# Eight slots for tap products, a norm moved to group 10, and the experts' turns written out without the wait at their end

**Profiler page.** The page is one execution under the profiler, slowest core; times in us unless marked ns, Lnnn a source line. Parts: engine busy times, 40 slices in busy tenths (PEclk is TensorE's granted clock), DMA queues, the critical chain, the costliest instruction groups (busy, mean ns, idle before and its releaser), DMA issues. The chain is left out here.

```text
span 1626.4 us, 19955 instructions
## 1 busy us (share of the span) xinstructions
PE 1331.3 (82%) x7105; PEld 785.5 (48%) x7148; DVE 1041.1 (64%) x1582; ACT 823.2 (51%) x1149; POOL 611.0 (38%) x479
## 2 busy tenths in 40 slices
PE   4265686888687788785888998888899999999996
PEld 1021232344234334454534345332368888888886
DVE  2387996899599999227383643725577555455546
ACT  3567757855774563214574774866542222222221
POOL 3188788578767766111000000001123232232233
PEclk8577787999798899897999999999999999999998
DMA  5043442333243332000000000000041322222111
GB/s 174 32 156 110 159 148 91 126 130 127 79 143 118 125 130 89 0 21 1 1 1 3 1 1 2 1 2 30 3 139 40 112 86 92 84 93 62 60 61 56
DMA packets 67457, 117.42 MB, mean 72 GB/s; under 512 B 7713, under 2 KB 17185, under 8 KB 67361
## 3 DMA queue, kind: packets, MB, share of 16 engines
q1 hardware_dynamic: 67360, 116.19, 21.5%
HBM read 109.61 MB, written 6.55 MB: 71 GB/s over the span
## 5 line engine op out<-in xcount | busy, mean ns | idle before, releaser
L1292 ACT ACTIVATE probs<-banks 128x1024 f32<-128x1024 f32 (+3 forms) x320 | 268.7, 894 | 140.8 <-PE banks L1563 76.2
L551 DVE TENSOR_TENSOR_SCAN h<-decay,h_last,banks 128x512 f32<-128x512 f32 x256 | 325.0, 1270 | 1.4 <-ACT decay L312 0.9
L223 POOL TENSOR_TENSOR h<-h,c_rep 128x1024 f32<-128x1024 f32 x128 | 302.2, 2361 | 51.8 <-DVE h L551 43.8
L709 PE MATMUL banks<-du,pick 128*128 128x512 f32 x256 | 153.7, 625 | 109.1 <-DVE h L551 84.8
L1725 POOL TENSOR_TENSOR e_h_lo<-e_hid,e_h_hi 128x512 fp32r<-128x512 f32 x96 | 124.2, 1294 | 296.8 <-ACT e_h_hi L1752 296.8
L312 ACT ACTIVATE decay<-decay,a_rep 128x512 f32<-128x512 f32 x256 | 177.2, 716 | 101.9 <-DMA decay<-step_sizes 100.9
L1745 ACT ACTIVATE e_silu<-banks 128x512 f32<-128x512 f32 x96 | 57.3, 597 | 294.5 <-PE banks L1898 294.5
L541 DVE TENSOR_TENSOR banks<-banks,b_rep 128x512 f32<-128x512 f32 x256 | 173.7, 679 | 44.9 <-PE banks L709 44.0
L1787 DVE TENSOR_TENSOR e_gu<-e_silu,banks 128x512 f32<-128x512 f32 x96 | 66.0, 687 | 172.0 <-PE banks L1898 168.7
L1560 PE MATMUL banks<-qT,kT 128*128 128x512 bf16 (+3 forms) x597 | 157.5, 359 | 22.4 <-ACT probs L1292 15.1
L709 PEld LDWEIGHTS banks<-du,pick 128*128 128x128 f32 x256 | 53.7, 212 | 210.5 <-DVE h L551 156.5
(11 more groups left out here) (259 smaller groups left out, 2651.1 us busy)
## 6 DMA issues: line engine op xcount, KB each, us to landing
decay<-step_sizes SPq DMA_DIRECT2D x256, 256.0 KB
e_c_ring<-routing_weights SPq DMA_DIRECT2D x64, 192.0 KB, 2.9
e_c_ring<-routing_weights SPq DMA_DIRECT2D x64, 128.0 KB, 2.9
step_sizes<-v SPq DMA_DIRECT2D x4, 1024.0 KB, 5.0
e_c_ring<-routing_weights SPq DMA_DIRECT2D x64, 64.0 KB, 2.5
gu_raw<-in_gu_wT_dram SPq DMA_DIRECT2D x4, 768.0 KB, 4.8
e_gu_raw<-in_gu_wT_dram SPq DMA_DIRECT2D x4, 768.0 KB, 4.9
x_tok<-in_x_dram SPq DMA_DIRECT2D x4, 512.0 KB, 7.8
```

The source lines that it names most:

```text
L223: pool.tensor_tensor(h[:, Q % HELD, j:j + 2, :], h[:, Q % HELD, j:j + 2, :], c_rep[:, c % 2:c % 2 + 1, :].broadcast_to([P, 2, CHUNK]), ALU ...
L551: dve.tensor_tensor_scan(h[:, Q % HELD, j, :], decay[:, K % DECAYS, :], banks[:, U + K % 4, :], h_last[:, column(K)], ALU.mult, ALU.add).t ...
L709: pe.matmul(banks[:, U + K % 4, :], pick[:, j % 2, i, :], du[:, s, j // 2, :], start=True, stop=True).then_inc(s_uf, 1)
L1292: act.activation(probs[:, u % RING, 2 * hp:2 * hp + 2, off:], banks[:, 2 * (w % 2):2 * (w % 2) + 2, off:], ACT.Exp).then_inc(s_exp, 1)
```

**Starting point.**

| | before |
|---|---|
| time, median of 3 runs | 1626.46 us (1623.89 to 1626.49) |
| profiled execution: its own time, its span | 1628.18 us, 1626.4 us |
| busy PE | 1331.3 us (82%) |
| busy DVE | 1041.1 us (64%) |
| busy ACT | 823.2 us (51%) |
| busy POOL | 611.0 us (38%) |
| mean granted clock of TensorE | 0.914 |
| packets of the instruction queues q8 and q14 | 54 (0.88 MB), 43 (0.34 MB) |

**Reference program.**

```python
# state-space layer: causal convolution of 4 taps over each of 512 channels, then a scan
xc = conv_general_dilated(xc, conv_w, window_strides=(1,), padding=[(3, 0)],
                          feature_group_count=512)
xc = silu(xc + conv_b)
h = dA * h + (dt_t * u_t)[..., None] * B_t          # for every token, 512 x 16 states
y_t = sum(h * C_t, axis=-1) + D_param * u_t
y = y * silu(z)
# MLP (fwht is the Walsh-Hadamard transform)
x = layernorm(x + fwht(silu(x @ W1.T) * (x @ W3.T)) @ W2.T)
# experts: 32, with 96 hidden units each; c_e is the token's routing weight
for w_gu, w_d, c_e in experts:
    g, u = split(x @ w_gu.T)
    acc = acc + (silu(g) * u) @ w_d.T * c_e[:, None]
x = layernorm(x + acc)
```

**Patch.** Tap products of the chunks after the first go to the eight slots of `hid`, which the MLP uses at other times, so that ScalarE waits only for the addition eight products back; the first chunk keeps the two slots of `taps`. ScalarE's norm behind the MLP moves from group 5 to group 10 of the turn. The three later turns of the experts are written out in every engine's program, with the conditions decided ahead of time. TensorE's wait for the last addition at the end of a turn is dropped, and the first down product of a turn waits for it instead.

```diff
--- before.py
+++ after.py
@@ -161,6 +161,10 @@
         def rows_of(a):
             return a.rearrange("(s p) t -> p s t", p=P)
 
+        def tap_at(M):
+
+            return taps[:, M % 2, :] if M < EK * (TAPS - 1) else hid[:, M % HK, :]
+
         def tiles_of(k):
             return x_tok[:, k * CT:(k + 1) * CT, :]
 
@@ -250,7 +254,7 @@
                     pool.wait_ge(s_tap, M + 1)
                     if tap:
                         pool.wait_ge(s_conv, M)
-                    pool.tensor_tensor(cv[:, e, :], cv[:, e, :], taps[:, M % 2, :], ALU.add).then_inc(s_conv, 1)
+                    pool.tensor_tensor(cv[:, e, :], cv[:, e, :], tap_at(M), ALU.add).then_inc(s_conv, 1)
 
                 def root(k, layer):
                     n = k * 2 + layer
@@ -315,7 +319,8 @@
                     if k:
                         act.wait_ge(s_rstd, 2)
                         act.wait_ge(s_xnT, k * DK)
-                        act.wait_ge(s_conv, k * EK * (TAPS - 1))
+                        if k == 1:
+                            act.wait_ge(s_conv, EK * (TAPS - 1))
                     else:
                         act.wait_ge(s_x, 16)
                         act.wait_ge(s_rstd, 1)
@@ -341,11 +346,16 @@
                 def tap_products(k, e, tap):
                     M = (k * EK + e) * (TAPS - 1) + tap
                     act.wait_ge(s_cv0, k * EK + e + 1)
-                    if e == 0:
-                        act.wait_ge(s_xnT, (k + 1) * DK)
-                    if M >= 2:
-                        act.wait_ge(s_conv, M - 1)
-                    act.activation(taps[:, M % 2, :], x_hist[:, e, tap:tap + CHUNK], ACT.Copy, scale=conv[:, e, tap:tap + 1]).then_inc(s_tap, 1)
+                    if k == 0:
+                        if e == 0:
+                            act.wait_ge(s_xnT, DK)
+                        if M >= 2:
+                            act.wait_ge(s_conv, M - 1)
+                    else:
+                        if k >= 3 and e == 0:
+                            act.wait_ge(s_down, 4 * (k - 2))
+                        act.wait_ge(s_conv, max(M - HK + 1, EK * (TAPS - 1)))
+                    act.activation(tap_at(M), x_hist[:, e, tap:tap + CHUNK], ACT.Copy, scale=conv[:, e, tap:tap + 1]).then_inc(s_tap, 1)
 
                 def keep_history(k):
                     act.wait_ge(s_tap, (k + 1) * EK * (TAPS - 1))
@@ -478,7 +488,7 @@
                         if pre and u in TAP_SLOTS:
                             n = TAP_SLOTS.index(u)
                             tap_products(c + 1, n // 3, n % 3)
-                        if c >= 2 and u == 5:
+                        if c >= 2 and u == 10:
                             layer_norm(c - 2, 1, s_keep)
                         if post and u == 18:
                             layer_norm(c - 1, 0, s_x1)
@@ -1704,7 +1714,7 @@
                                 load_routing(r + 1, m + HELD - ITEMS)
 
                     turn(0, True)
-                    with sp.Fori(0, TURNS - 2) as r:
+                    for r in range(TURNS - 2):
                         turn(r + 1, True)
                     turn(TURNS - 1, False)
                     for c in range(CHUNKS):
@@ -1728,11 +1738,11 @@
                             if first and m == 4:
                                 rest_of_features(pool, CHUNKS - 1)
                             if not first and m > HALF + BLOCKS and m % BLOCKS == 1:
-                                with pool.If(r > TURNS - 2):
+                                if r > TURNS - 2:
                                     e_root((m - HALF) // BLOCKS - 1)
 
                     turn(0, True)
-                    with pool.Fori(0, TURNS - 1) as r:
+                    for r in range(TURNS - 1):
                         turn(r + 1, False)
                     e_root(CHUNKS - 1)
 
@@ -1755,7 +1765,7 @@
                             elif first:
                                 gate(r + 1, m + 2 - ITEMS)
                             else:
-                                with act.If(r < TURNS - 1):
+                                if r < TURNS - 1:
                                     gate(r + 1, m + 2 - ITEMS)
                             if first and m == LOGITS_AT:
                                 exponents(act, CHUNKS - 1)
@@ -1763,7 +1773,7 @@
                     for m in range(2):
                         gate(0, m, True)
                     turn(0, True)
-                    with act.Fori(0, TURNS - 1) as r:
+                    for r in range(TURNS - 1):
                         turn(r + 1, False)
 
                 @block.vector
@@ -1820,7 +1830,7 @@
                             elif first:
                                 multiply(r + 1, m + LAG - ITEMS)
                             else:
-                                with dve.If(r < TURNS - 1):
+                                if r < TURNS - 1:
                                     multiply(r + 1, m + LAG - ITEMS)
                             if first and m == 0:
                                 finish_rows(dve, "transpose", last - 1, 5)
@@ -1859,7 +1869,7 @@
 
                             c, at = (m - HALF) // BLOCKS, m % BLOCKS
                             if not first and c > at and at < 2:
-                                with dve.If(r > TURNS - 2):
+                                if r > TURNS - 2:
                                     if at == 0:
                                         moments(c - 1)
                                     else:
@@ -1872,7 +1882,7 @@
                     finish_rows(dve, "moments", last)
                     multiply(0, 1, True)
                     turn(0, True)
-                    with dve.Fori(0, TURNS - 1) as r:
+                    for r in range(TURNS - 1):
                         turn(r + 1, False)
                     moments(CHUNKS - 1)
                     layer_norm(CHUNKS - 2)
@@ -1901,7 +1911,7 @@
                     def down(r, m):
                         b, c, k3 = place(r, m)
                         pe.wait_ge(s_hlo, r * ITEMS + m + 1)
-                        if k3 == 0 and m:
+                        if k3 == 0 and (r or m):
                             pe.wait_ge(s_acc, r * 2 * CHUNKS + m // BLOCKS)
 
                         for j in range(CT):
@@ -1918,7 +1928,7 @@
                             elif first:
                                 up(r + 1, m + LAG - ITEMS)
                             else:
-                                with pe.If(r < TURNS - 1):
+                                if r < TURNS - 1:
                                     up(r + 1, m + LAG - ITEMS)
                             if first and m == 0:
                                 finish_columns(pe, "transpose", last - 1, 5)
@@ -1929,14 +1939,13 @@
                             if first and m == ROUTED:
                                 finish_columns(pe, "transpose", last, 5)
                             down(r, m)
-                        pe.wait_ge(s_acc, (r + 1) * 2 * CHUNKS)
 
                     last = CHUNKS - 1
                     up(0, 0, True)
                     back_to_tokens(pe, GROUPS - 1, last)
                     up(0, 1, True)
                     turn(0, True)
-                    with pe.Fori(0, TURNS - 1) as r:
+                    for r in range(TURNS - 1):
                         turn(r + 1, False)
 
 
```

**Effect.** New time over old: 0.9926, so faster.

The changed kernel takes 1612.51 us (median of 5 runs, 1611.33 to 1617.29) against 1626.46 us before (median of 5, 1623.89 to 1627.65). The ratio is 0.9926 with a 95% interval of 0.9912 to 0.9939, that is 12.0 us less, between 9.9 and 14.3. The two medians lie 14.0 us apart; the gain is told here by the ratio, which is taken over all runs of both kernels and has an interval.

A forecast was written before the change was run, and what follows sets the result against it. TensorE was taken to limit the experts' stage and VectorE the state-space stage. The sum was 1626.5 - 7 (experts) - 3 (state-space) = 1616.5 us; predicted 1617 us, range 1611 to 1623.

The forecast's parts named there:

- state-space term: State-space stage: VectorE's idle time where z_silu comes late shrinks, about 5 us, of which 3 us are counted.
- The experts' term: Experts' stage: TensorE's idle time before each later turn, 5.6 us, goes; counted as 7 us with restarts.
- a restart costs a little more: Experts' turn boundaries: restarting TensorE costs beyond its idle time; around the second, an excess of 3.6 us where 1.98 was idle.
- The branches bring nothing: Experts' loops: the branches that go are hidden behind TensorE, so removing them gains nothing.
- The rival: Experts' last three turns: loading written-out code holds up TensorE 0.2 us per item, 14 us, giving 1630.5 us; slower 0.04.
- The discount: State-space stage: VectorE may give back part of the 5 us waiting for the next chunk's rows, so 3 are counted.
- Moving ScalarE's norm behind the MLP from group 5 to group 10: State-space stage: moving this norm only shifts ScalarE's slack; no gain is counted.

**Why the prediction was right, and which terms were mis-sized.**

The forecast of 1617 us was 4.5 us above the measured 1612.51, inside its range of 1611 to 1623. It said 9.5 us faster; the measured gain is 12.0 us (9.9 to 14.3). Both places of the gain and both mechanisms were as forecast; one of the two terms was less than half of what was measured.

**The main cause of the outcome is idle time taken off the limiting engine in two stages.** In the experts' stage TensorE no longer waits at the end of a turn for VectorE's addition into x_tok; with that wait moved alone, and the loops kept, the kernel took 1616.86 us against 1625.78 (ratio 0.9951, 8.0 us). In the state-space stage ScalarE no longer waits for GpSimd ahead of tap products, and its z_silu (the gate silu(z) that VectorE multiplies by) reaches VectorE earlier; with the eight slots alone the kernel took 1618.84 us against 1625.78 (ratio 0.9960, 6.5 us). The two intervals reach from 5.4 to 10.7 us and from 4.2 to 8.8 us, so their sum, 14.5 us, does not contradict the 12.0 of the whole; where the 2.5 us between them lie is not shown. That the forecast of the whole was nearer than its state-space term is in part luck.

**The experts' term, 7 us for TensorE's waits at the start of the three later turns, was right in its mechanism and nearly in its size.** The idle times of 1.65, 1.98 and 1.96 us, 5.6 in sum, fell to 3 x 0.20 us, and the distance of the additions on the two sides of a boundary went from 15.73, 17.61 and 16.01 us to 13.83 each, 7.9 us in all. Of the 7.9 us, 5.0 are idle time and 1.6 are the clock: at the one boundary of 17.61 us the granted clock of TensorE fell to 0.68 and 0.75 in the 6 us behind the gap. The other 1.3 us, 0.4 at each boundary, are neither, and may be called the cost of a restart. The prediction had read "a restart costs a little more" off that one boundary, an excess of 3.6 us where 1.98 was idle, and so took the clock for the restart.

**"The branches bring nothing" held for the time.** With the turns written out and the wait kept, the kernel took 1625.54 us against 1625.78. With all of the change but the written-out turns it took 0.9926 of the time before, as the changed kernel did.

**The rival, that loading the written-out code holds up TensorE and the kernel takes 1630.5 us, did not happen.** The instruction queue q8 moved 63 packets instead of 54, and TensorE was busy 104.76 of 105 us from 1394 to 1499 us, at a granted clock of 1.00.

**The term that was mis-sized is the state-space one: 3 us were counted; with the eight slots alone the kernel took 6.5 us less (4.2 to 8.8), and in the changed kernel the stretch from VectorE's `v` to its last addition to `row` measured 7.1 us less (647.14 to 640.06).** The step summed 3.29 us for the first turn and about 1 us for each of the next two, 5 us, and then took 2 off, for what VectorE "may give back at its next wait". The idle time at z_silu fell by 3.29, 1.23 and 1.20 us, 5.72 in sum, near the 5. The discount was what failed. At the next wait, for TensorE's rows of the next chunk, 1.1 us came back: it grew in the first turn from 3.97 to 4.79 us and in the second from 4.22 to 4.57, and stood at 4.49 against 4.56 in the third. But in the first turn two small waits of the scan behind z_silu, 0.48 and 0.59 us, went as well, and these the sum did not have. Together with small changes of other waits, VectorE's idle time over the whole stretch fell by 6.7 us, from 125.8 to 119.0.

Why so little came back is argued and not shown: in the order of the programs the work that releases the rows' wait stands behind decays, and the decays behind VectorE's own scans, so that an earlier VectorE makes all of that earlier. One pair of profiles also does not give this stage's gain to the microsecond: in three profiles with the stage unchanged the stretch took 647.1, 649.3 and 649.7 us, with only the norm moved 647.5, and in three with the eight slots 640.1, 640.4 and 643.6.

**Moving ScalarE's norm behind the MLP from group 5 to group 10 brings nothing that the time shows**, as forecast: alone it gave 1626.76 us against 1625.78 (ratio 1.0004, 0.9994 to 1.0014).

That z_silu's lateness is the link between the slots and the time was tried by itself: with two slots as before, but the z gates put ahead of one tap product and its wait, VectorE's three idle times fell from 13.09 to 8.34 us and the kernel took 1623.49 us against 1626.60. Of 4.75 us of idle time 2.6 (0.7 to 4.4) reached the end. There a discount like the prediction's did apply: 1.6 us came back at waits of the scan. So z_silu's lateness costs time, and it carries only a part of what the slots gained; the slots also took scan waits away instead of adding some. How the 6.5 us divide is not shown beyond these waits.

**What to carry to other kernels.**

A wait at the end of a loop body that guards a buffer belongs at the first instruction that uses the buffer; here that put one set of products, 2.7 us of TensorE's work, between the signal and the wait, and was worth 8 us in a kernel of 1626, with the loops kept. A slack engine's waits matter only where its output arrives late at the limiting engine: 29 us of ScalarE's waiting went, and 5.7 us of VectorE's. Before taking a discount for time "given back at the next wait", look what releases that wait and what other waits the change touches: with the eight slots 1.1 us came back and 1.07 us of other waits went; with work merely put in another order 1.6 us came back.

**What the hardware showed that was not expected.**

At one of the three boundaries of the kernel before, the clock of TensorE fell, and at the two others, one of them with nearly the same gap, it did not. Busy time, clock, DMA share and GB/s of three stretches behind a gap of 1.98 us, then of two behind a gap of 1.96 us:

```profile
1411.50:1414.50 3.00, 2.99 (x9) 2.45 (x10) 0.00 (x0) 0.93 (x2) 0.00 (x0) 0.68 0.18 67
1414.50:1417.50 3.00, 3.00 (x17) 2.63 (x17) 1.07 (x2) 0.18 (x1) 1.27 (x1) 0.75 0.00 0
1417.50:1420.50 3.00, 3.00 (x17) 2.51 (x16) 0.43 (x2) 1.11 (x2) 0.36 (x1) 1.00 0.29 79
...
1516.50:1519.50 3.00, 2.97 (x13) 2.46 (x14) 0.00 (x0) 1.12 (x2) 0.08 (x1) 1.00 0.20 69
1519.50:1523.00 3.50, 3.50 (x23) 3.14 (x22) 1.38 (x2) 0.62 (x2) 1.22 (x1) 1.00 0.08 30
```

A mean of 0.68 and 0.75 between stretches of 1.00 is the lower of the two levels, 1.2 GHz, for some of the time (from 1413.00 to 1416.00 us the mean is 0.50). In the timeline the starts of up products then go from 0.23 us apart to 0.43:

```profile
1412.07 0.40 PE L1898 MATMUL banks<-xT_hi,gu_lo 128*128 128x512 f32 x1
1412.31 0.39 PE L1898 MATMUL banks<-xT_hi,gu_hi 128*128 128x512 f32 x1
...
1413.76 0.63 PE L1898 MATMUL banks<-xT_lo,gu_hi 128*128 128x512 f32 x1
1414.18 0.63 PE L1898 MATMUL banks<-xT_hi,gu_lo 128*128 128x512 f32 x1
```

It cost 17.61 - 16.01 = 1.6 us against the boundary with the nearly equal gap. All four profiles of kernels that kept both the loops and the wait at the turn's end show it at exactly one boundary: the kernel before at the second, and those with the eight slots alone, with the norm moved alone and with the z gates put ahead of a tap product at the third, with distances of 17.60, 17.63 and 17.61 us there and 16.00 at the second. Behind the third gap with the norm moved alone:

```profile
1518.00:1521.00 3.00, 2.84 (x9) 2.29 (x10) 0.00 (x0) 0.78 (x2) 0.00 (x0) 0.71 0.22 78
1521.00:1524.00 3.00, 3.00 (x17) 2.61 (x16) 0.92 (x2) 0.34 (x1) 1.28 (x1) 0.73 0.00 0
```

The profile with the turns written out, with gaps of 1.45 us, shows it at none, and neither do the three with the wait moved, whose granted clock behind all three boundaries is 1.00. The Trainium skill, "TensorE: Matmul & The Clock Gate", section What's actually happening, says that the clock gate has two levels and that how busy the array has been of late picks one; the trace agrees, with falls behind 1.96 and 1.98 us of idle time. In these profiles one gap in three thus cost 1.6 us more than the others, and this is a part of what moving the wait gained.

Identical code took times that differ by 7 us in the attention stage (490.3 to 497.1 us in eight profiles), with mean granted clocks of 0.94 to 0.96 over it. The three longest, 496.4 to 497.1 us, are those of the three kernels that have the norm moved to group 10, and the five others took 490.3 to 494.1. No run settles whether that is more than chance: the norm moved alone, timed, leaves room for up to 2.3 us of cost (ratio 1.0004, 0.9994 to 1.0014), and a cost of that size would also bring the 14.5 us of the parts to the 12.0 of the whole. A difference of 2 us read from two profiles therefore needs a stretch in which the code acts, and the timed runs beside it.
